# Routing inside the mixing stage's tile loop, scatters begun there, and fewer experts split beside the shared ones

### What is the reference?

```python
x = x + _L0_xattn_ref(_layernorm(x), ctx, mask, ...)          # out @ Wo is its last step
x = x + _L0_ffn_ref(_layernorm(x), gate_w, w_gate, w_up, w_down, sw_gate, sw_up, sw_down)
...
    scores = jax.nn.sigmoid(x @ gate_w)
    group_scores = jnp.max(scores.reshape(T, N_GROUPS, epg), axis=-1)      # 4 groups of 8 experts
    _, top_groups = jax.lax.top_k(group_scores, N_LIMITED_GROUPS)
    ...                                                     # the two best groups are masked out
    _, selected_experts = jax.lax.top_k(masked_scores, K)                  # K = 6
    weights = jnp.take_along_axis(original_scores, selected_experts, axis=-1)
    weights = weights / jnp.sum(weights, axis=-1, keepdims=True)
    ...                                                     # rows sorted by expert
    g = jax.lax.ragged_dot(xs, w_gate, group_sizes)
    u = jax.lax.ragged_dot(xs, w_up, group_sizes)
    d = jax.lax.ragged_dot(jax.nn.silu(g) * u, w_down, group_sizes)
    expert_out = jnp.sum(d[unsort_idx].reshape(T, K, H) * weights[..., None], axis=1)
    shared = jax.nn.silu(x @ sw_gate) * (x @ sw_up) @ sw_down
    return (expert_out + shared).reshape(B, S, H)
```

### Which lines change?

In the mixing stage routing moves into the tile loop, for two tiles at a time: `pick` chooses the experts, `grow` turns the running counts into numbers of blocks (each expert has its first block under its own number; further blocks are given out, in order, as its count grows past a multiple of 256), and `place_rows` gives the row numbers. ScalarE applies the exponential a tile at a time and writes the high halves of the rows; all row tiles stay in SBUF, the last six of them in a buffer that lives on into the experts stage. From turn 7 GpSimd issues five scatters a turn, 60 of the 96 in this stage. In the experts stage the other 36 scatters read the kept rows, without loads. Ten experts are split beside the shared one's turns instead of 21, and the other 22 in the first 22 routed turns, one each.

```diff
-NWORD = -(-NBX // PACK)
+NWORD = -(-(NBX - NE) // PACK)
+LATE = 6
+FIRST_SEND = 7
+SENDS_A_TURN = 5
...
+            def scatter(n):
+                t, k = n // TOPK, n % TOPK
+                if k == 0:
+                    pool.wait_ge(s["routed"], t // 2 + 1)
+                    pool.wait_ge(s["row_lo"], t + 1)
+                nc.gpsimd.indirect_dma_start(io.xd, bass.IndirectOffsetOnAxis(g.idx[:, t, k:k + 1], 0),
+                                             rows_of(t), None).then_inc(sent, 16)
...
+            sends = TOPK * (NT - LATE)
+            n = 0
+            for t in range(NT + 1):
+                if t < NT:
+                    rstd(t)
+                if t >= 1:
+                    low_rows(t - 1)
+                if t >= FIRST_SEND:
+                    for _ in range(SENDS_A_TURN):
+                        if n < sends:
+                            scatter(n)
+                            n += 1
+            while n < sends:
+                scatter(n)
+                n += 1
+            pool.wait_ge(sent, 16 * sends)
...
+            def pick(n):
+                ts, pair = slice(2 * n, 2 * n + 2), (2 * n, 2 * n + 1)
+                dve.wait_ge(s["scored"], 2 * n + 2)
+                own(nc.vector.tensor_scalar(sc[:, ts], sc[:, ts], 1.0, None, ALU.add)).done()
+                own(nc.vector.reciprocal(sc[:, ts], sc[:, ts])).done()
+                own(nc.vector.tensor_reduce(gm[:, ts, 0:NG], sc[:, ts].rearrange("p t (g e) -> p t g e", e=EPG), AX.X,
...
+                nc.vector.tensor_scalar(sel[:, ts], er[:, ts, 0:NE], 9.0, None, ALU.is_equal).then_inc(s["picked"], 1)
+                dve.wait_ge(s["picked"], 2 * n + 1)
+                for t in pair:
+                    own(nc.vector.tensor_tensor(cum[:, t + 1], cum[:, t], sel[:, t], ALU.add)).done()
+                dve.sem_inc(s["picked"], 1)
...
+            def grow(n):
+                dve.wait_ge(s["counted"], n + 1)
+                passed(dve, gate)
+                own(nc.vector.tensor_scalar(need[:, 0], pC[0:NE, 0:TT], 1.0 / BT, 0.5 - 0.5 / BT, ALU.mult,
+                                            ALU.add)).done()
+                own(nc.vector.tensor_scalar(need[:, 0], need[:, 0], 1.0, None, ALU.max)).done()
+                own(nc.vector.tensor_scalar(extra[:, n + 1], need[:, 0], MAGIC, MAGIC + 1.0, ALU.add,
+                                            ALU.subtract)).done()
+                nc.vector.tensor_tensor(opened[:, n % 2], extra[:, n + 1], extra[:, n], ALU.subtract)\
+                    .then_inc(s["grown"], 1)
...
+            def place_rows(n):
+                ts, pair = slice(2 * n, 2 * n + 2), (2 * n, 2 * n + 1)
+                first, new, more = (got[:, k] for k in range(3))
+                rank = pR[0:TT, 0:2 * NE].rearrange("p (t e) -> p t e", e=NE)
+                def both(x):
+                    return x.unsqueeze(1).to_broadcast([TT, 2, NE])
+                dve.wait_ge(s["numbered"], n + 1)
+                passed(dve, gate)
+                own(nc.vector.tensor_copy(got[:].rearrange("p k e -> p (k e)"), pI[0:TT, 0:XC])).done()
+                own(nc.vector.tensor_tensor(step[:], first, more, ALU.subtract))
+                own(nc.vector.scalar_tensor_tensor(past[:], both(more), float(BT), rank, ALU.mult, ALU.is_le)).done()
+                own(nc.vector.scalar_tensor_tensor(step[:], step[:], float(BT), start[:], ALU.mult, ALU.subtract))
+                own(nc.vector.tensor_tensor(slot[:], rank, both(start[:]), ALU.add)).done()
+                own(nc.vector.tensor_tensor(step[:], step[:], new, ALU.mult)).done()
+                own(nc.vector.tensor_tensor(past[:], past[:], both(step[:]), ALU.mult))
+                own(nc.vector.tensor_tensor(start[:], start[:], step[:], ALU.add)).done()
+                own(nc.vector.tensor_tensor(slot[:], slot[:], past[:], ALU.add)).done()
+                own(nc.vector.scalar_tensor_tensor(g.slot[:, ts], slot[:], NE * BT + 1.0, sel[:, ts], ALU.add,
+                                                   ALU.mult)).done()
+                for t in pair:
+                    own(nc.vector.max(s8[:, t], g.slot[:, t]))
+                own.done()
+                nc.vector.tensor_scalar(g.idx[:, ts], s8[:, ts, 0:TOPK], 1.0, None, ALU.subtract)\
+                    .then_inc(s["routed"], 1)
+                nc.vector.scalar_tensor_tensor(place[:, n], first, 1.0, new, ALU.add, ALU.mult)\
+                    .then_inc(s["listed"], 1)
...
+            dve.wait_ge(s["made"], 11 + PACK)
+            for t in range(NT + 5):
+                if 0 <= t - 1 < NT:
+                    normalise(t - 1)
+                    split_x(t - 1)
+                if t < NT:
+                    residual(t)
+                if t % 2 and t >= 3 and (t - 3) // 2 < NG2:
+                    pick((t - 3) // 2)
+                if t % 2 == 0 and t >= 4:
+                    if (t - 4) // 2 < NG2:
+                        grow((t - 4) // 2)
+                    if t >= 6 and (t - 6) // 2 < NG2:
+                        place_rows((t - 6) // 2)
...
+            for t in range(NT + 5):
+                if 0 <= t - 2 < NT:
+                    route(t - 2)
+                if t < NT:
+                    project(t)
+                if t % 2 == 0 and 0 <= (t - 4) // 2 < NG2:
+                    count((t - 4) // 2)
+                if t % 2 and t >= 5 and (t - 5) // 2 < NG2:
+                    numbers((t - 5) // 2)
+                if 0 <= t - 1 < NT:
+                    turn_x(t - 1)
...
-    EARLY = 21
+    EARLY = 10
     AHEAD = 4
-    LONG = NSH + 2 * (NE - EARLY)
+    LONG = NSH + NE - EARLY
     FIRST = [NE, NE + 1]
     LINE = FIRST + list(range(NE))
     AT = {e: n for n, e in enumerate(LINE)}
-    SENDS = [(t, k) for t in range(NT) for k in range(TOPK)]
+    SENDS = [(t, k) for t in range(NT - LATE, NT) for k in range(TOPK)]
...
-            n = EARLY + (u - NSH) // 2
-            return [n] if u >= NSH and u % 2 == 0 and n < NE else []
+            n = EARLY + u - NSH
+            return [n] if u >= NSH and n < NE else []
...
-            def rows(t):
-                wait(sp, sent[t % XR], 16 * TOPK * (t // XR))
-                sp.dma_start(xr[:, t % XR], io.xd[NBX * BT + t * TT:NBX * BT + (t + 1) * TT, :])\
-                    .then_inc(r_in[t % XR], 16)
+            load_x(sp, gate, (0, 0, 0))
             sp.wait_ge(s["zeroed"], 1)
-            rows(0)
-            load_x(sp, gate, (0, 0, 0))
             for e in FIRST:
                 weights(e)
-            for t in range(1, XR):
-                rows(t)
             load_x(sp, gate, (2, 0, 1))
             for u in range(NSH):
                 for e in experts_at(u):
                     weights(e)
-                if XR + u < NT:
-                    rows(XR + u)
             for u in range(NSH, NSH + AHEAD):
                 for e in experts_at(u):
                     weights(e)
-            for n in range(XR):
-                sp.wait_ge(sent[n], 16 * TOPK * (NT // XR))
+            sp.wait_ge(sent, 16 * len(SENDS))
...
             def scatter(t, k):
-                if k == 0:
-                    pool.wait_ge(r_in[t % XR], 16 * (t // XR) + 16)
                 nc.gpsimd.indirect_dma_start(io.xd, bass.IndirectOffsetOnAxis(g.idx[:, t, k:k + 1], 0),
-                                             xr[:, t % XR], None).then_inc(sent[t % XR], 16)
+                                             g.xr[:, t - (NT - LATE)], None).then_inc(sent, 16)
```

More of the change, by code:

```diff
@@ L924, in mix0_phase @@
 def mix0_phase(nc, g, io):
+    NG2 = NT // 2
+    XC = 3 * NE
     with phase(nc) as (ctx, a):
@@ L950, in mix0_phase @@
         ones = a.sb("m_ones", [128, 128], F16)
+        minus = a.sb("m_minus", [NE, NE], F16)
         before = a.sb("m_before", [128, 128], F16)
-        spread = a.sb("m_spread", [NE, 2, NE], F16)
+        rule = a.sb("m_rule", [NE, 2, XC], F16)
         sel = a.sb("m_sel", [TT, NT, NE], F16)
-        need = a.sb("m_need", [NE, 128])
-        need16 = a.sb("m_need16", [NE, 128], F16)
-        slot = a.sb("m_slot", [TT, NT, NE])
+        cum = a.sb("m_cum", [TT, NT + 1, NE], F16)
+        need = a.sb("m_need", [NE, 2, TT])
+        extra = a.sb("m_extra", [NE, NG2 + 1, TT], F16)
+        opened = a.sb("m_opened", [NE, 2, TT], F16)
+        got = a.sb("m_got", [TT, 3, NE])
+        start = a.sb("m_start", [TT, NE])
+        step = a.sb("m_step", [TT, NE])
+        past = a.sb("m_past", [TT, 2, NE])
+        slot = a.sb("m_slot", [TT, 2, NE])
         s8 = a.sb("m_s8", [TT, NT, 8])
+        place = a.sb("m_place", [TT, NG2, NE])
+        number = a.sb("m_number", [TT, NG2, NE])
+        hit = a.sb("m_hit", [TT, NG2, NE])
         jcol = a.sb("m_jcol", [128, 1])
-        past = a.sb("m_past", [128, NE])
-        bcol = a.sb("m_bcol", [128, 1])
+        bcol = a.sb("m_bcol", [TT, 1])
         digit = a.sb("m_digit", [1, PACK])
@@ L972, in mix0_phase, with rows_of @@
         x_in = [a.sem(f"m_x_in{i}") for i in range(2)]
```

(176 more changed lines are left out.)

86 lines of the change are left out of this document (34 added, 52 removed).

### What does the profiler show before the change?

One profiled execution on the slowest core, in us unless ns is written; L12 is line 12 of the kernel. 1 busy time (PEld: TensorE's weight loads), 2 busy tenths in 40 slices (PEclk: granted clock), 3 DMA queues, 4 the chain that ended last, 5 costly groups with the idle time before them and its releaser, 6 DMA issues. The chain is left out here.

```text
span 4505.4 us, 102740 instructions
## 1 busy us (share of the span) xinstructions
PE 3831.0 (85%) x34578; PEld 2946.1 (65%) x34578; DVE 3457.5 (77%) x5405; ACT 2418.6 (54%) x4087; POOL 2745.0 (61%) x2148
## 2 busy tenths in 40 slices
PE   5659999999999999999997825892199999999945
PEld 3427777767777777777776813782167777777734
DVE  4658888878888887888885236645789999999957
ACT  4625555555555555555554014441168888888833
POOL 5667877767767776777871244345635555655532
PEclk8879999999999999999999957996599999999956
DMA  6257778868878787788774537764345545455410
GB/s 247 106 125 164 166 169 175 167 149 171 165 165 166 164 168 160 159 171 176 165 158 115 173 111 191 182 167 118 111 127 132 129 132 129 132 127 133 112 33 26
DMA packets 1236085, 657.20 MB, mean 146 GB/s; under 512 B 1087825, under 2 KB 1162449, under 8 KB 1230654
## 3 DMA queue, kind: packets, MB, share of 16 engines
q1 hardware_dynamic: 1218654, 606.60, 58.4%
q0 software_dynamic: 9216, 22.03, 1.7%
q10 hardware_dynamic: 7760, 22.55, 1.4%
HBM read 187.16 MB, written 142.34 MB: 73 GB/s over the span
## 5 line engine op out<-in xcount | busy, mean ns | idle before, releaser
L113 PE MATMUL a_pa<-a_pTh,a_ch 125*128 125x224 f16 x3072 | 798.3, 260 | 24.1 <-issue 12.4
L2024 POOL TENSOR_TENSOR b_pTl<-b_pe,b_pTh 125x1344 f16<-125x1344 f32 x192 | 539.8, 2812 | 427.6 <-ACT b_pTh L2083 393.5
L115 PE MATMUL a_pa<-a_pTh,a_cl 125*128 125x224 f16 x3072 | 797.6, 260 | 0.0
L114 PE MATMUL a_pa<-a_pTl,a_ch 125*128 125x224 f16 x3072 | 797.4, 260 | 0.0
L704 ACT ACTIVATE a_pr<-a_pr,a_nmax 112x1500 f32<-112x1500 f32 x256 | 395.1, 1543 | 561.5 <-DVE a_nmax L783 561.5
L832 POOL TENSOR_TENSOR a_ksq<-a_kb 125x512 f32<-125x512 f32 x384 | 434.4, 1131 | 282.3 <-DVE a_kb L765 207.4
L849 POOL TENSOR_TENSOR a_kb<-a_kb,a_rk 125x512 f32<-125x512 f32 x384 | 511.3, 1331 | 68.5 <-POOL a_kb L849 34.3
L783 DVE CUSTOM_DVE_ANT_0 a_pr<-a_ps,a_mask 112x1500 f32<-112x1500 f32 x256 | 439.6, 1717 | 128.7 <-PE a_ps L115 128.6
L797 DVE SCALAR_TENSOR_TENSOR a_pl<-a_pr,a_inv,a_ph 112x1500 f16<-112x1500 f32 x256 | 508.5, 1987 | 12.8 <-ACT a_ph L711 11.3
L2129 DVE TENSOR_REDUCE b_mx<-b_ps 112x3 f32<-112x1500 f32 x256 | 438.8, 1714 | 51.4 <-PE b_ps L2206 50.8
L2076 ACT ACTIVATE b_pe<-b_pt 125x448 f32<-125x448 f32 x768 | 393.3, 541 | 110.4 <-PE b_pt L2228 105.0
(11 more groups left out here) (377 smaller groups left out, 10823.2 us busy)
## 6 DMA issues: line engine op xcount, KB each, us to landing
b_ks<-b_kn SPq DMA_DIRECT2D x768, 93.8 KB
scratch_cT<-a_cT SPq DMA_DIRECT2D x64, 768.0 KB
b_cT<-scratch_cT SPq DMA_DIRECT2D x32, 1536.0 KB
a_ctx<-ctx SPq DMA_DIRECT2D x128, 360.0 KB
scratch_xd<-q_zero ACTq DMA_DIRECT2D x4, 4736.0 KB
scratch_yd<-e_y SPq DMA_DIRECT2D x74, 256.0 KB
scratch_oT<-a_ot SPq DMA_DIRECT2D x16, 896.0 KB, 4.5
m_oT<-scratch_oT SPq DMA_DIRECT2D x16, 896.0 KB
```

The lines of the kernel that those rows point to most:

```text
L113: nc.tensor.matmul(out, a_hi, b_hi, start=start, stop=False)
L114: nc.tensor.matmul(out, a_hi, b_lo, start=False, stop=False)
L115: return nc.tensor.matmul(out, a_lo, b_hi, start=False, stop=stop)
L2024: nc.gpsimd.tensor_tensor(pTl[:, n % 2, :, 0:RP], pe_[:, n % NP], pTh[:, n % 2, :, 0:RP], ALU.subtract).then_inc(s["l_pool"], 1)
```

### How long did it take before?

| what | value |
|---|---|
| median of 3 runs | 4458.01 us (4454.43 to 4459.38) |
| span of the profiled execution | 4505.4 us |
| busy share of the span: TensorE, VectorE, ScalarE, GpSimd | 85%, 77%, 54%, 61% |
| busy of 25 us from 3000 us (routed blocks): TensorE, VectorE, GpSimd; DMA share | 24.38, 11.92, 10.69 us; 0.71 |
| busy of 10 us from 2600 us (routing): TensorE, VectorE, GpSimd; DMA share | 0.00, 9.64, 0.00 us; 0.00 |
| busy of 10 us from 2680 us (scatters): TensorE, VectorE, GpSimd; DMA share | 1.49, 0.00, 7.56 us; 0.37 |

### What happened to the run time?

Slower: a run takes 0.84% more time than it did.

| | before | after |
|---|---|---|
| median | 4456.78 us (4454.43 to 4459.38, 4 runs) | 4493.53 us (4487.81 to 4495.18, 4 runs) |
| ratio, 95% interval | | 1.0084 (1.0071 to 1.0096) |
| span of a profiled execution of that length | 4452.5 us (a second trace) | 4490.7 us |

The change made the kernel 37 us slower. The trace of before that the prediction read is of an execution 48 us longer than the timed ones; a second trace of the same kernel spans 4452.5 us, and all comparisons from here on are with that one.

What follows compares the result with a forecast made beforehand. Two stages in a row, the mixing loop with its routing tail and the experts stage, carry the change: 74 us saved less 33, nothing from mixing, plus a few us from TensorE, gives 4412 us, 8 times in 10 between 4370 and 4442.

Steps and rivals of the forecast that it cites:

- A routed turn goes from 3.5 to 5.2 us, 33 us lost: Experts stage, first 22 routed turns: one split beside each and weights queued ahead of block loads cost 33 us.
- The shared turns take 103 us in place of 177, 74 saved: Experts stage before the first routed block: 36 scatters done in 45 us, then 14 shared turns at about 5 us.
- The mixing stage comes out even: Mixing loop and routing tail together: 11 us saved in the tail, about offset by longer loop turns.
- The loop's part: Mixing loop: five scatters need 6.2 us against 5.19 us GpSimd idle, so about nine turns grow by 1 us.
- The tail shrinks by 11 us: Routing tail after the mixing loop: some 29 us falls to 18 us for last pair's steps, sums and block list.
- A few us from a steadier TensorE: Whole kernel: a few us gained from a steadier TensorE, on top of the 41 us.
- The way to end slower: Scatters delay mixing-loop loads, routed turns reach 7 us, shared stage stalls 60 us: 4480 us; slower by over 0.2%, 0.08.

### Why was the prediction wrong?

The prediction was 4412 us, 45 faster than before, in a range of 4370 to 4442; measured were 4493.5, 37 slower than before's 4456.8. The main cause of the slowdown is the new split schedule in the first 22 routed turns (a turn works on one block of 256 rows): one expert's weights are loaded and split in every turn, instead of every second, and the block loads wait behind those weights. These turns grew from 78.8 to 147.9 us. With the old schedule put back alone the changed kernel took 4441.5 us; with the new schedule alone the kernel before took 4523.7.

- **"A routed turn goes from 3.5 to 5.2 us, 33 us lost": this step failed.** It took 6.7 us, 69 us lost (and 22 turns of 5.2 us would have been 37 us lost, not 33: the sum was off too). I had named the queue order, and then priced the turn by VectorE's work for a split, with little for the queue. What I didn't follow is the circle that it closes. There are three staging buffers, and weights are loaded four turns ahead: in turn u the queue can't issue them before VectorE has finished the split of turn u+1, and only then comes the load of block u+2. VectorE's split of turn u+3, which the queue needs in turn u+2, comes behind the products of that very block. In the kernel before, with a split in every second turn, this wait came to 2 us in these turns; in the changed kernel it was 60.2 us, in ten waits. Two small edits show it: with the block load put ahead of the weights the turn fell to 4.7 us and the kernel to 4455.6 us; with the weights loaded three turns ahead, so that the buffer is free in time, though they still stood first, the turn fell to 4.6 us and the kernel to 4446.4 us. The Trainium skill, in "DMA: Bandwidth & Descriptors", section "Issuing engines are not separate DMA queues", says that issuing from a second engine saves only the time that the issuing sequencer spends. This trace shows what else may be in that time: a wait for a semaphore, 60 us of it, that had nothing to do with the load behind it. No run here issues the weights from a second engine.
- **The other 23 us of these turns are left with the wait nearly gone, and go with the added splits.** At 4.6 us a turn they still take 101.8 us, against 78.8. By then the DMA share is 0.88 and VectorE is busy for some 80 of the 102 us; which of the two sets the turn was not told apart. The 5.2 us that I gave would have been too high had the queue not waited.
- **"The shared turns take 103 us in place of 177, 74 saved": half right.** They took 106.8 us, and the 36 scatters 46 us, for 45 forecast. But the 177 us (185 from the start of the stage, by that trace) came from one trace, of an execution 48 us longer than the timed ones; in a second trace, of a usual length, the stretch that is 106.8 us after was 146.8 us. So 40 us were saved, not 74. The excess was to be seen: the page's span was 4505.4 us beside timed runs of 4454 to 4459, VectorE was once idle for 27 us there, and the 96 scatters took 41 us more than their price of 120. I counted that as a cost which the change would take away; in the second trace it is 6 us.
- **"The mixing stage comes out even": it lost 13 us.** The loop's part, nine turns longer by 1 us and a little more, was met in size, by luck: the loop grew from 103.3 to 114.4 us, but not for the reason given. I expected GpSimd's five scatters a turn to stretch it, and with no scatter in it at all it took 117.2. What stretches most turns is VectorE's added steps, to which I gave only "a little"; that is read from the trace. In a turn that picks experts, the normalisation started 6.1 us after the residual, for 2.3 us before, and the 3.7 to 4 us for which VectorE used to wait ahead of its next step in TensorE's output had shrunk to 0.9. A turn's idle time isn't a budget for an in-order engine: what is put ahead of the normalisation delays TensorE's transposes, though VectorE is never busy for the whole turn. Some 4 of the 11 us lie in two turns of 8.97 us, and there only in part in these steps: in the first of them VectorE waited 2.9 us for TensorE's transposes, at a granted clock of 0.82.
- **"The tail shrinks by 11 us": it grew by 1.7, and this is where the mixing stage's sum broke.** VectorE was done 27.4 us after the last `m_rs` step (GpSimd's part of a tile's normalisation), for 32.1 before, so even its own work shrank by 5 us and not by 11. And the stage couldn't end until the last scatters had landed, 7.65 us after GpSimd issued the last of them; with all 60 issued behind the loop the same 7.64 us passed, and VectorE was long done. Before, the next stage began 0.9 us after VectorE's last step.
- **"A few us from a steadier TensorE" didn't come.** The granted clock of the whole execution was 0.923, for 0.928 before.
- **The way to end slower was priced at 4480 us, with 0.08 for slower.** Its own terms, 40 us in the loop, routed turns of 7 us and a shared stage that stalls for 60 us, add some 140 us to 4412 and would give 4550. Its routed turns of 7 us were nearly the measured 6.7. The scatters that delay the loop's loads, and the shared stage that goes on stalling, didn't happen. With the saving cut to 40 us, the 69 us lost in the routed turns alone were enough.

This case also shows that the pieces were worth unequal things. With the old split schedule, all the rest of the change (routing in the loop, 60 early scatters, rows kept on the chip) makes the kernel 0.35% faster (ratio 0.9965, 0.9952 to 0.9978); with the new one it can't pay for it.

### What carries over to other kernels?

Where a load queue serves two streams, write down for each entry what it waits for, and in which turn that becomes true: a prefetch deeper than its buffers (here four turns ahead with three) can turn into a wait, and what stands behind it in the queue waits too. Before a stage is priced from a trace, hold the span of that trace against the timed runs, and if it is longer, look for the excess in the stage first. And what an in-order engine can take on in a loop isn't its idle time but the slack ahead of the step that the others wait for.

### What did the runs show of the hardware?

TensorE lost speed through the waits, beside the waits themselves. In the 22 slow turns its granted clock was 0.75, for 0.98 before, and 0.92 with the same splits and the weights loaded three turns ahead, most of the wait gone. In one such turn it had stood idle for 6.46 us, from 2762.07 to 2768.53 us, and its products of 256 columns then started 0.21 us apart (every third at 2769.12 and 2769.76) until about 2771 us and 0.11 us apart later (2771.53 and 2771.64), the two levels of 1.2 and 2.4 GHz. The Trainium skill, "TensorE: Matmul & The Clock Gate", section "Back-to-back issue gap", gives N/1.2 ns at the lower level and N/2.4 + 2.5 ns at the higher for products by themselves. An estimate from it for 256 columns is 213 and 109 ns; the trace agrees, with 0.21 and 0.11 us.

The lower level shows in the mixing loop too. Turns of 7.3 to 7.8 us alternate there, but some last 8.97 us, and one of them shows a granted clock of 0.82 (busy time by stretch, changed kernel):

```profile
2525.00:2532.70 7.70, 6.41 (x58) 5.82 (x57) 5.74 (x33) 0.99 (x3) 1.18 (x3) 0.98 0.54 188
2532.70:2541.67 8.97, 8.10 (x63) 7.77 (x62) 5.38 (x25) 0.99 (x3) 1.18 (x3) 0.82 0.36 118
```

In the turn ahead of it TensorE had stood idle for no more than 0.87 us at a time, so what lets the clock fall there isn't shown. Without the scatters four of the fifteen turns lasted 8.97 us, with them two; why fewer with them stays open.
